# A masked top-25 neighbour maximum on Trainium2: one running maximum, a ring for the further items, and other places for three steps of group 0

## The chip, the cores and the metric

The kernel runs on one core of one Trainium2 chip. The metric is the device time of one execution in microseconds (us). Five engines with instruction streams of their own work beside each other: TensorE (PE; its weight loads are shown as PEld), VectorE (DVE), ScalarE (ACT), GpSimd (POOL) and SyncE (SP, which only issues DMAs here). They meet at semaphores: an instruction waits until a counter has reached a value, and a finished instruction raises one.

## The reference

```python
h = jnp.maximum(_layernorm(x, axis=-1), 0.0)          # x: (8, 1024, 128)
mask = adj != 0                                        # adj: (8, 1024, 1024)
pri = -jnp.arange(N)
vals, idx = top_k(where(mask, pri, -inf), 25)          # the first 25 neighbours of each node
feats = where(valid, h[idx], -inf)
agg = feats.max(axis=2)                                # maximum over them, per channel
agg = where(degree <= 25, maximum(agg, 0.0), agg)
out = x + relu(concat([h, agg]) @ W + b)
```

Every row of `adj` has its diagonal and a few more ones (a density of about 0.004), so a node has some five neighbours.

## The kernel before, in words

The 8 x 1024 nodes are worked in 16 groups (G) of 512. For a group, the mask is made 0 or 1 on ACT (`zero_one`, L435, four tiles per group, with the row sums as degrees), turned by DMA, and its columns are split into 8 chunks of 128 neighbours. PE multiplies each chunk by a triangle (`number`, L617, into `prefix`), which gives each neighbour its rank within the chunk; ACT copies the ranks to `rank` (`ranks`, L452). DVE makes one-hot picks from the ranks (`low_picks`, `high_picks`, `last_picks`), and PE gathers with them: a pick times `h` gives, for 512 nodes, the features of the neighbour of that rank. `h` is split into three bf16 parts (`hpart`; ACT makes the first and second part, POOL the remainder and the third part, two groups, that is 8 chunks, to a slot), so every gather takes three matmuls of 512 columns.

A group has twelve such tiles (i = 0 to 11, TILES): tiles 0 to 7 have six matmuls, tiles 8 to 11 (`gather_high`) twelve. Each fills one of two PSUM buffers `got`, 1024 wide. The maxima are kept in `acc`. Before the change there are two running maxima, one for even and one for odd tiles: tiles 0 and 1 are copied into them (by ACT in `start_maxima`, L484; in group 0 by DVE, L893), tiles 2 to 11 are taken in by DVE (`maxima`, L898), and `join` (L923) folds twice: 1024 elements, then 512, into `agg`. PE may fill a `got` again once the tile before it there has been taken (`wait_taken`, L218, `free_tile`, L677).

Neighbours of a rank that these tiles don't cover are **further items**: (chunk, level) pairs, 31 in all, between none and five in a group. DVE sorts them into keys (`sort_keys`, L873). ACT walks the keys and makes a pick for each item with two operations (`select`, L524: |rank - level| and then relu(1 - it)), in a ring of four. PE walks the keys too (`further_items`, L235, from `gather_more`, L714), which reads each key from memory, takes chunk and level from it, and loops over the levels within. It uses half of `prefix` for each item in turn, and DVE takes each item into the maximum (`maxima_more`, L904). On PE the items stand between tile 10 and tile 11. I call the stretch from the end of tile 10 to the start of tile 11 an **item section**.

Small steps stand between the tiles: `row_of_degrees` (PE, L634, a transposed row of the largest degrees; `is_long`, L498, on ACT makes a flag of it, and `cut`, L655 and L882, reads that flag on PE and DVE and branches), `count_row` (PE, L642; it waits for `most_in_chunks`, L857, on DVE and for `over_room`, L508, on ACT, and both wait for POOL's `count_chunks`, L373), `turn_h` and `finish` (PE, L734 and L742; the product with `W`). The order of all of it is written out by hand, per engine, in the loops at L570 (ACT), L764 (PE) and L949 (DVE).

Of the kernel before, what the change touches and what calls it, by code (L numbers as in the profile page):

```python
# [43 lines left out]
def gnn_layer(nc, x, adj, w, b, out):  # L44
# [8 lines left out]
    OWN = TILES - 2  # L53
# [8 lines left out]
    with ctx:  # L62
# [16 lines left out]
        pick_more = sb("pick_more", [P, SEL, GN], BF16)  # L79
        xs = sb("xs", [P, XB, NT, C], F32)  # L80
# [4 lines left out]
        acc = sb("acc", [P, 2, 2, PAIR, GN], F32)  # L85
# [81 lines left out]
        joined = sem("joined")  # L167
# [63 lines left out]
        def chunks_with_more(eng, par):  # L231

            return eng.value_load(more[0:1, par, ACTIVE:ACTIVE + 1], min_val=0, max_val=NQ)

        def further_items(eng, par, active, item):  # L235

            with eng.If(active):
                with eng.Fori(0, active) as t:
                    key = eng.value_load(more[0:1, par, bass.ds(t, 1)], min_val=0, max_val=2 * NQ * (P - STATIC + 1) + 2 * NQ - 1)
                    first = STATIC - (key // NQ) % 2  # L240
                    with eng.Fori(0, key // (2 * NQ)) as level:
                        item(key % NQ, level + first)
                eng.nop()
# [190 lines left out]
        def _(act):  # L434
# [89 lines left out]
            def select(g):  # L524
# [5 lines left out]
                act.wait_ge(rank_dve, HQ)  # L530

                def item(chunk, level):
# [3 lines left out]
                    wait_apart(act, more_got, s + 1)  # L536
                    nc.scalar.activation(off_by[:, bass.ds(s % 2, 1), :], rank[:, g % 2, bass.ds(chunk, 1), :], ACT.Abs,  # L537
# [6 lines left out]
                further_items(act, g % 2, chunks_with_more(act, g % 2), item)  # L544
# [17 lines left out]
            for t in range(NT):  # L562
                zero_one(1, t)
            over_room(0)
            second_part(1)
            for t in range(NT):
                zero_one(2, t)
            is_long(1)

            for k in range(G):  # L570
                for n in range(2 if k > 0 else 0):
                    start_maxima(k, n)
# [37 lines left out]
        def _(pe):  # L610
# [23 lines left out]
            def row_of_degrees(g):  # L634
# [4 lines left out]
                wait(pe, levels_done, max(g - 1, min(g, 1)))  # L639
                nc.tensor.matmul(small[0:1, DEGREES:DEGREES + P], degree_most[:, 0:1], id_f[:], start=True, stop=True).then_inc(degree_row, 1)  # L640

            def count_row(g):  # L642
# [3 lines left out]
                pe.wait_ge(degree_read, min(g + 2, G) if g > 0 else 1)  # L646
# [67 lines left out]
            def gather_more(k):  # L714

                pe.wait_ge(more_done, k + 1)
                active = chunks_with_more(pe, k % 2)
                pe.wait_ge(rank_done, NQ * min(k + 2, G))

                def item(chunk, level):  # L720
                    d = pe.snap(further, min_val=0, max_val=G * NQ * P)

                    pe.wait_ge(sel_done, d + 3)
                    pe.wait_ge(more_max, d + 1)
                    for part in range(PARTS):
                        last = nc.tensor.matmul(prefix[:, bass.ds(d % PAIR, 1), :].rearrange("p o n -> p (o n)"),  # L726
                                                hpart[:, (k // 2) % 2, bass.ds(chunk, 1), part, :].rearrange("p o c -> p (o c)"),
                                                pick_more[:, bass.ds(d % SEL, 1), :], start=(part == 0), stop=(part == PARTS - 1))
                    last.then_inc(more_got, 1)
                    pe.reg_add(further, further, 1)  # L730

                further_items(pe, k % 2, active, item)

            def turn_h(g):  # L734

# [28 lines left out]
            for k in range(G):  # L764
# [3 lines left out]
                for i in range(TILES):  # L768
# [4 lines left out]
                    if i == 1:  # L773
                        count_row(k)
# [251 lines left out]
```

## Time and profile before

| | |
|---|---|
| median of 3 runs | 520.01 us (519.58 to 520.1) |
| the profiled execution | 518.01 us, span 516.1 us |
| PE busy | 455.9 us, 88% of the span |
| DVE busy | 388.0 us, 75% |
| ACT busy | 288.2 us, 56% |
| POOL busy | 151.5 us, 29% |
| mean granted TensorE clock | 0.964 of full |

The profile is one execution, taken by the hardware profiler. Times are microseconds from the span's start unless marked ns. A row of the timeline gives the start, the duration, the engine, the source line, the operation, what it writes and reads, how many instructions are merged, and in brackets the idle time of that engine just before it with what ended that. Matmuls overlap in the pipeline, so the ends that are shown for them are modelled.

### The profile page before, as it was taken

What the parts mean: (1) busy time and instruction counts of PE and PEld (TensorE: products, weight loads), DVE (VectorE), ACT (ScalarE), POOL (GpSimd) and SP (SyncE); (2) the same over time, 40 slices, a digit from 0 to 9 for tenths busy, and PEclk for the clock granted to TensorE, in tenths of its full rate; (3) what the DMA queues carried; (4) which work ended last, traced back from release to release, by engine and by line L of the source; (5) the groups of instructions that cost most, each with busy time, mean ns of one, the idle gap of its engine ahead of it and who ended that gap; (6) DMA issues with size and microseconds to landing.
All of it is one profiled execution on the core that took longest, in us unless ns stands there. A gap on an engine that the chain in (4) does not pass through costs nothing.

```text
span 516.1 us, 8523 instructions
## 1 busy us (share of the span) xinstructions
PE 455.9 (88%) x2155; PEld 214.0 (41%) x2206; DVE 388.0 (75%) x661; ACT 288.2 (56%) x526; POOL 151.5 (29%) x269
## 2 busy tenths in 40 slices
PE   0549999999979799996998989989999999999983
PEld 0114453544335244442443534444444545454532
DVE  1528887898848658986696868868889898888742
ACT  5747765665676657467367664767474655242210
POOL 2242333333203313333230333212433333332200
PEclk9979999999989989998999999999999999999986
DMA  8999645565253262812635336263725040000000
GB/s 247 323 295 275 152 168 99 188 88 195 47 127 121 41 204 54 223 57 46 196 82 116 132 62 207 60 130 122 198 85 82 23 83 21 2 22 2 21 1 20
DMA packets 94403, 59.60 MB, mean 115 GB/s; under 512 B 69521, under 2 KB 86162, under 8 KB 94354
## 3 DMA queue, kind: packets, MB, share of 16 engines
q1 hardware_dynamic: 94354, 59.00, 43.8%
q8 instruction: 25, 0.41, 0.3%
q14 instruction: 24, 0.20, 0.1%
HBM read 37.88 MB, written 4.19 MB: 82 GB/s over the span
## 4 chain that ended last, share of the span: by engine, by line
PE 68%; issue 12%; DVE 10%; DMA 4%; ACT 2%; POOL 1%; ACTq 1%; DVEq 1%; SPq 1%; POOLq 0%
PE got L686 50%; PE prefix L631 6%; DVE acc L902 6%; PE misc L754 3%; DVE pick_low L832 3%; PE prefix L726 3%; PE misc L755 3%; DVE acc L916 2%; DMA adj_i<-in_adj_dram 2%; DMA last_row<-rank 1%; PE misc L739 1%; PE misc L750 1%; PE small L640 1%; DMA maskT<-adj_a 1%; ACT off_by L537 1%
## 5 line engine op out<-in xcount | busy, mean ns | idle before, releaser
L902 DVE TENSOR_TENSOR acc<-acc,got 128x1024 f32<-128x1024 f32 x160 | 194.9, 1218 | 66.5 <-PE got L686 64.6
L686 PE MATMUL got<-pick_low,hpart 128*128 128x512 bf16 x746 | 187.0, 385 | 4.5 <-DVE pick_low L832 1.5
L686 PE MATMUL got<-pick_high,hpart 128*128 128x512 bf16 x757 | 174.6, 387 | 1.4 <-issue 0.5
L686 PEld LDWEIGHTS got<-pick_high,hpart 128*128 128x128 bf16 x768 | 76.1, 100 | 97.2 <-issue 11.2
L686 PEld LDWEIGHTS got<-pick_low,hpart 128*128 128x128 bf16 x768 | 73.2, 99 | 93.4 <-issue 10.8
L457 ACT CAST rank<-prefix 128x1024 bf16<-128x1024 f32 x60 | 60.5, 1008 | 36.8 <-PE prefix L631 21.6
L444 ACT ACTIVATE adj_a<-adj_i 128x1024 bf16<-128x1024 uint32 x64 | 67.1, 1048 | 1.1 <-DMA adj_i<-in_adj_dram 0.6
L490 ACT COPY acc<-got 128x1024 f32<-128x1024 f32 x30 | 30.4, 1012 | 57.8 <-PE got L686 57.2
L380 POOL TENSOR_SCALAR above<-last_row 16x256 bf16<-16x256 bf16 x16 | 17.5, 1096 | 135.1 <-DMA last_row<-rank 135.1
L832 DVE TENSOR_SCALAR pick_low<-rank 128x2048 bf16<-128x2048 bf16 x64 | 56.1, 899 | 0.0
L358 POOL TENSOR_TENSOR hpart<-hrest,hpart 128x512 bf16<-128x512 f32 x16 | 18.6, 1160 | 119.9 <-ACT hpart L482 119.9
L726 PE MATMUL prefix<-pick_more,hpart 128*128 x77 | 25.9, 416 | 21.7 <-DVE acc L916 15.7
L631 PE MATMUL prefix<-maskT,tri_rank 128*128 128x512 bf16 x127 | 40.0, 394 | 4.9 <-DMA maskT<-adj_a 3.2
L916 DVE TENSOR_TENSOR acc<-acc,prefix 128x512 f32<-128x512 f32 x31 | 21.3, 688 | 24.5 <-PE prefix L726 17.7
L537 ACT ACTIVATE off_by<-rank,level_neg x31 | 22.4, 722 | 27.8 <-issue 21.8
L522 ACT ACTIVATE y<-misc 128x512 f32<-128x512 f32 x16 | 9.6, 597 | 48.3 <-PE misc L755 48.3
L847 DVE TENSOR_SCALAR pick_high<-rank,third_level 128x1024 bf16<-128x1024 bf16 x64 | 36.3, 567 | 0.0
L354 POOL TENSOR_TENSOR hrest<-h,hpart 128x512 f32<-128x512 f32 x16 | 18.5, 1153 | 52.9 <-ACT hpart L478 52.9
L390 POOL TENSOR_TENSOR y<-y,xs 128x512 f32<-128x512 f32 x16 | 20.2, 1260 | 30.4 <-ACT y L522 30.4
L840 DVE TENSOR_SCALAR pick_high<-rank 128x2048 bf16<-128x2048 bf16 x32 | 26.1, 817 | 3.7 <-issue 3.7
L754 PE MATMUL misc<-w_t,hT 128*128 128x128 f32 x128 | 27.4, 297 | 0.0
L540 ACT ACTIVATE pick_more<-off_by,one_t x31 | 22.4, 722 | 7.3 <-ACT off_by L537 7.3
(86 smaller groups left out, 392.0 us busy)
## 6 DMA issues: line engine op xcount, KB each, us to landing
adj_i<-in_adj_dram SPq DMA_DIRECT2D x15, 2048.0 KB, 8.5
out_dram<-y SPq DMA_DIRECT2D x16, 256.0 KB, 2.4
xs<-in_x_dram SPq DMA_DIRECT2D x14, 256.0 KB, 3.0
adj_i<-in_adj_dram SPq DMA_DIRECT2D x4, 512.0 KB, 6.7
maskT<-adj_a SPq DMA_TRANSPOSE x64, 3.3
xs<-in_x_dram SPq DMA_DIRECT2D x1, 512.0 KB, 9.7
last_row<-rank SPq DMA_DIRECT2D x32, 4.0 KB, 1.7
w_t<-in_L_gnn_W_dram SPq DMA_DIRECT2D x1, 128.0 KB
```

Of the source, the lines that this page charges most:

```text
L444: nc.scalar.activation(adj_a[:, g % 2, t, :], adj_i[:, g % 2, t, :].bitcast(U32), ACT.Sign, accum_out=degree[:, g % 4, t:t + 1]).then_inc( ...
L457: nc.scalar.copy(rank[:, g % 2, PAIR * i:PAIR * (i + 1), :], prefix[:]).then_inc(rank_done, PAIR)
L490: nc.scalar.copy(acc[:, k % 2, n, :, :], got[n][:]).then_inc(started, 1)
L537: nc.scalar.activation(off_by[:, bass.ds(s % 2, 1), :], rank[:, g % 2, bass.ds(chunk, 1), :], ACT.Abs, bias=level_neg[:, bass.ds(level, 1) ...
L631: nc.tensor.matmul(prefix[:, q % PAIR, :], tri_rank[:], maskT[:, g % 2, q, :], start=True, stop=True).then_inc(prefix_done, 1)
L686: made = nc.tensor.matmul(bank, hpart[:, (k // 2) % 2, chunk, part, :], pick[:, level, chunk, :], start=(first and part == 0), stop=(last ...
L726: last = nc.tensor.matmul(prefix[:, bass.ds(d % PAIR, 1), :].rearrange("p o n -> p (o n)"), hpart[:, (k // 2) % 2, bass.ds(chunk, 1), part ...
L754: nc.tensor.matmul(o, hT[:, g % 2, t * P:(t + 1) * P], w_t[:, 0, :], start=False, stop=False)
L832: v.tensor_scalar(pick_low[:, level, HQ * half:HQ * (half + 1), :], rank[:, g % 2, HQ * half:HQ * (half + 1), :], MARK + level, None, ALU. ...
L847: v.tensor_scalar(pick_high[:, 1, :, :].rearrange("p (c r) n -> p c r n", c=2)[:, :, r, :], rank[:, g % 2, :, :].rearrange("p (c r) n -> p ...
L902: v.tensor_tensor(acc[:, k % 2, i % 2, :, :], acc[:, k % 2, i % 2, :, :], got[i % 2][:], ALU.max).then_inc(max_done, 1)
L916: v.tensor_tensor(acc[:, k % 2, 0, 0, :], acc[:, k % 2, 0, 0, :], prefix[:, bass.ds(d % PAIR, 1), :].rearrange("p o n -> p (o n)"), ALU.ma ...
```

## The change

It has three parts. (1) One running maximum for all tiles: only tile 0 of a group is copied, tiles 1 to 11 are taken in by DVE, and the 1024-wide fold is gone. (2) For each further item ACT copies the chunk's three parts of `h` into a ring of four (`part_more`) beside the pick, and PE reads ring slots in one loop over the number of items. ACT alone walks the keys. (3) In group 0, PE's count row goes from tile 1 to tile 4, the degree row of group 1 from tile 3 to tile 2 and that of group 2 from tile 4 to tile 5; DVE's reduction for the count row goes from tile 0 to tile 3, the sorting of keys from tile 4 to tile 7; ACT makes the second part of `h` of group 1 in the middle of the four `zero_one` of group 1, and `is_long(1)` ahead of those of group 2.

```diff
-    OWN = TILES - 2
+    OWN = TILES - 1
+        part_more = sb("part_more", [P, SEL, PARTS, C], BF16)
-        acc = sb("acc", [P, 2, 2, PAIR, GN], F32)
+        acc = sb("acc", [P, 2, PAIR, GN], F32)
...
         def wait_taken(eng, k, i):
-            if i < 2:
-                eng.wait_ge(started, 2 * k + i + 1)
+            if i == 0:
+                eng.wait_ge(started, k + 1)
             else:
-                eng.wait_ge(max_done, OWN * k + i - 1)
+                eng.wait_ge(max_done, OWN * k + i)
...
-            def start_maxima(k, n):
-                act.wait_ge(got_done, TILES * k + n + 1)
+            def start_maxima(k):
+                act.wait_ge(got_done, TILES * k + 1)
                 wait(act, agg_done, k - 1)
-                nc.scalar.copy(acc[:, k % 2, n, :, :], got[n][:]).then_inc(started, 1)
+                nc.scalar.copy(acc[:, k % 2, :, :], got[0][:]).then_inc(started, 1)
...
                 act.wait_ge(rank_dve, HQ)
+                act.wait_ge(split_pool, 2 * (g - g % 2 + 2))
                 def item(chunk, level):
                     wait_apart(act, sel_done, s + 1)
                     wait_apart(act, more_got, s + 1)
+                    nc.scalar.copy(part_more[:, bass.ds(s % SEL, 1), :, :].rearrange("p o n c -> p (o n c)"),
+                                   hpart[:, (g // 2) % 2, bass.ds(chunk, 1), :, :].rearrange("p o n c -> p (o n c)"))
...
             for t in range(NT):
                 zero_one(1, t)
+                if t == 1:
+                    second_part(1)
             over_room(0)
-            second_part(1)
+            is_long(1)
             for t in range(NT):
                 zero_one(2, t)
-            is_long(1)
...
-                active = chunks_with_more(pe, k % 2)
+                total = items_of(pe, k % 2)
                 pe.wait_ge(rank_done, NQ * min(k + 2, G))
-                further_items(pe, k % 2, active, item)
+                with pe.If(total):
+                    with pe.Fori(0, total) as _:
+                        d = pe.snap(further, min_val=0, max_val=G * NQ * P)
+                        pe.wait_ge(sel_done, d + 3)
+                        pe.wait_ge(more_max, d + 1)
+                        for part in range(PARTS):
+                            last = nc.tensor.matmul(prefix[:, bass.ds(d % PAIR, 1), :].rearrange("p o n -> p (o n)"),
+                                                    part_more[:, bass.ds(d % SEL, 1), part, :].rearrange("p o c -> p (o c)"),
+                                                    pick_more[:, bass.ds(d % SEL, 1), :].rearrange("p o n -> p (o n)"),
+                                                    start=(part == 0), stop=(part == PARTS - 1))
+                        last.then_inc(more_got, 1)
+                        pe.reg_add(further, further, 1)
+                    pe.nop()
...
-                cut_at = 0 if k > 0 else 4
+                cut_at, count_at, degree_at = (0, 1, 4) if k > 0 else (4, 4, 5)
-                    if i == 1:
+                    if i == count_at:
                         count_row(k)
-                    if i == 3 and k == 0:
+                    if i == 2 and k == 0:
                         row_of_degrees(1)
-                    if i == 4 and k + 2 < G:
+                    if i == degree_at and k + 2 < G:
                         row_of_degrees(k + 2)
...
             def join(k):
-                a = acc[:, k % 2]
                 wait_taken(dve, k, TILES - 1)
-                v.tensor_tensor(a[:, 0], a[:, 0], a[:, 1], ALU.max).then_inc(joined, 1)
-                dve.wait_ge(joined, k + 1)
-                v.tensor_tensor(agg[:, k % 2, :], a[:, 0, 0], a[:, 0, 1], ALU.max).then_inc(agg_done, 1)
+                v.tensor_tensor(agg[:, k % 2, :], acc[:, k % 2, 0, :], acc[:, k % 2, 1, :], ALU.max).then_inc(agg_done, 1)
...
-                cut_at = 0 if k > 0 else 3
+                cut_at, count_at, sort_at = (0, 1, 4) if k > 0 else (4, 4, 7)
                 for i in range(TILES):
-                    if k == 0 and i < 2:
-                        first_maxima(i)
-                    if i > 1:
+                    if k + i == 0:
+                        first_maxima()
+                    if i > 0:
                         maxima(k, i)
                     if i == 0:
-                        if k == 0:
-                            most_in_chunks(0)
                         high_picks(k, 0)
-                    if i == 1:
-                        if k == 0:
+                    if k == 0:
+                        if i == 1:
                             most_degree(1)
+                        if i == 3:
+                            most_in_chunks(0)
+                        if i == cut_at:
+                            cut(1)
+                    if i == count_at:
                         count_of_chunks(k)
                     if i == 2:
                         high_picks(k, 1)
                         if k + 2 < G:
                             moments_of_tiles(k + 2)
                             most_degree(k + 2)
+                    if i == max(3, count_at):
                         last_picks(k, 0)
-                        if k == 0:
-                            cut(1)
-                    if i == 4:
+                    if i == sort_at:
                         sort_keys(k)
```

## Rows read from the trace of the kernel before

**Rows 1.** Page, parts 1 and 4: engines' busy time; the chain by engine.

```profile
PE 455.9 (88%) x2155; PEld 214.0 (41%) x2206; DVE 388.0 (75%) x661; ACT 288.2 (56%) x526; POOL 151.5 (29%) x269
...
PE 68%; issue 12%; DVE 10%; DMA 4%; ACT 2%; POOL 1%; ACTq 1%; DVEq 1%; SPq 1%; POOLq 0%
```

**Rows 2.** Groups of instructions by line: count | busy us, mean ns | idle before, releaser.

```profile
L902 DVE TENSOR_TENSOR acc<-acc,got 128x1024 f32<-128x1024 f32 x160 | 194.9, 1218 | 66.5 <-PE got L686 64.6
...
L490 ACT COPY acc<-got 128x1024 f32<-128x1024 f32 x30 | 30.4, 1012 | 57.8 <-PE got L686 57.2 <-remote 0.5
...
L478 ACT CAST hpart<-h 128x512 bf16<-128x512 f32 x16 | 9.9, 618 | 0.5
```

**Rows 3.** Timeline, VectorE at the boundary of groups 7 and 8.

```profile
282.55 0.69 DVE L840 TENSOR_SCALAR pick_high<-rank 128x2048 bf16<-128x2048 bf16 x1 [0.23 <-issue]
...
283.82 1.22 DVE L902 TENSOR_TENSOR acc<-acc,got 128x1024 f32<-128x1024 f32 x1 [0.42 <-PE got L686]
```

**Rows 4.** Busy time in the eight item sections with two or more items: stretch, length, engines.

```profile
271.70:276.10 4.40, 2.57 (x12) 0.92 (x11) 2.99 (x4) 4.24 (x10) 1.16 (x1) 1.00 0.00 0
...
sum 46.40, PE 24.09 PEld 8.70 DVE 26.52 ACT 34.54 POOL 7.04; mean PE 3.01 PEld 1.09 DVE 3.32 ACT 4.32 POOL 0.88
```

**Rows 5.** Timeline of item sections: four items (group 3), then three items (group 7).

```profile
142.70 0.72 ACT L540 ACTIVATE pick_more<-off_by,one_t  x1 [0.23 <-ACT off_by L537]
...
145.05 0.26 PEld L726 LDWEIGHTS prefix<-pick_more,hpart 128*128 x2 [2.14 <-issue]
...
267.51 0.72 ACT L537 ACTIVATE off_by<-rank,level_neg  x1 [0.39 <-ACT pick_more L540]
...
268.47 0.72 ACT L540 ACTIVATE pick_more<-off_by,one_t  x1 [0.23 <-ACT off_by L537]
...
270.87 0.72 ACT L537 ACTIVATE off_by<-rank,level_neg  x1 [1.68 <-issue]
...
273.92 0.69 DVE L916 TENSOR_TENSOR acc<-acc,prefix 128x512 f32<-128x512 f32 x1 [0.56 <-PE prefix L726]
...
275.15 0.81 PE L726 MATMUL prefix<-pick_more,hpart 128*128 x3 [1.72 <-DVE acc L916]
```

**Rows 6.** Timeline of group 0, all engines.

```profile
24.47 3.62 PE L686 MATMUL got<-pick_low,hpart 128*128 128x512 bf16 x8 [0.22 <-issue]
...
34.26 0.42 POOL L386 TENSOR_TENSOR in_both<-clipped 16x128 bf16<-16x128 bf16 x1
...
35.29 0.30 ACT L516 ACTIVATE over_pair<-pair_of,over_sum 16x4 bf16<-16x4 f32 x1
...
35.76 4.18 PE L686 MATMUL got<-pick_low,hpart 128*128 128x512 bf16 x12
...
36.17 1.15 POOL L358 TENSOR_TENSOR hpart<-hrest,hpart 128x512 bf16<-128x512 f32 x1 [1.50 <-ACT hpart L482]
...
40.08 0.18 ACT L444 ACTIVATION_READ_ACCUMULATOR adj_a<-adj_i 128x1 f32 x1
...
40.18 1.47 PE L686 MATMUL got<-pick_low,hpart 128*128 128x512 bf16 x6
...
40.77 0.20 ACT L506 ACTIVATE long_i<-excess_sum 1x1 int32<-1x1 f32 x1
...
42.28 0.59 PE L631 MATMUL prefix<-maskT,tri_rank 128*128 128x512 bf16 x2 [0.63 <-issue]
...
45.28 1.46 PE L686 MATMUL got<-pick_low,hpart 128*128 128x512 bf16 x6
```

**Rows 7.** Busy time by stretch of four us; behind POOL the granted clock.

```profile
32.00:36.00 4.00, 0.62 (x6) 0.36 (x7) 2.27 (x5) 1.20 (x4) 2.50 (x3) 0.50 0.99 210
```

**Rows 8.** Timeline of the tail, VectorE and PE.

```profile
505.03 1.22 DVE L926 TENSOR_TENSOR acc<-acc 128x1024 f32<-128x1024 f32 x1
...
506.29 0.69 DVE L929 TENSOR_TENSOR agg<-acc 128x512 f32<-128x512 f32 x1
...
510.71 0.63 PE L755 MATMUL misc<-w_t,agg 128*128 128x128 f32 x2
```

More of the change, by code:

```diff
@@ L229, in wait_apart, with items_of @@
             eng.sem_inc(passed, 1)
[L231 to L243, printed above, removed]
+        def items_of(eng, par):
+            return eng.value_load(more[0:1, par, TOTAL:TOTAL + 1], min_val=0, max_val=NQ * P)
         @block.sync
@@ L542, in item @@
                     act.reg_add(sel, sel, 1)
-                further_items(act, g % 2, chunks_with_more(act, g % 2), item)
+                active = act.value_load(more[0:1, g % 2, ACTIVE:ACTIVE + 1], min_val=0, max_val=NQ)
+                with act.If(active):
+                    with act.Fori(0, active) as t:
+                        key = act.value_load(more[0:1, g % 2, bass.ds(t, 1)], min_val=0, max_val=2 * NQ * (P - STATIC + 1) + 2 * NQ - 1)
+                        first = STATIC - (key // NQ) % 2
+                        with act.Fori(0, key // (2 * NQ)) as level:
+                            item(key % NQ, level + first)
+                    act.nop()
             sel = act.alloc_register("act_sel")
@@ L563, in _ @@
                 zero_one(1, t)
+                if t == 1:
+                    second_part(1)
             over_room(0)
-            second_part(1)
+            is_long(1)
             for t in range(NT):
                 zero_one(2, t)
-            is_long(1)
             for k in range(G):
-                for n in range(2 if k > 0 else 0):
-                    start_maxima(k, n)
+                if k > 0:
+                    start_maxima(k)
                 if k == 0:
@@ L638, in row_of_degrees @@
                 wait(pe, degree_read, g)
-                wait(pe, levels_done, max(g - 1, min(g, 1)))
+                wait(pe, levels_done, g - 1)
                 nc.tensor.matmul(small[0:1, DEGREES:DEGREES + P], degree_most[:, 0:1], id_f[:], start=True, stop=True).then_inc(degree_row, 1)
@@ L645, in count_row @@
                 pe.wait_ge(most_done, g + 1)
[L646 removed]
+                pe.wait_ge(degree_read, min(g + 2, G))
                 for c in range(2):
@@ L716, in gather_more @@
                 pe.wait_ge(more_done, k + 1)
-                active = chunks_with_more(pe, k % 2)
+                total = items_of(pe, k % 2)
                 pe.wait_ge(rank_done, NQ * min(k + 2, G))
[L720 to L730, printed above, removed]
-                further_items(pe, k % 2, active, item)
+                with pe.If(total):
[11 more added lines that the diff above has]
+                    pe.nop()
             def turn_h(g):
@@ L891, in cut, with first_maxima @@
                 dve.nop()
-            def first_maxima(n):
-                dve.wait_ge(got_done, n + 1)
-                v.tensor_copy(acc[:, 0, n, :, :], got[n][:]).then_inc(started, 1)
+            def first_maxima():
+                dve.wait_ge(got_done, 1)
+                v.tensor_copy(acc[:, 0, :, :], got[0][:]).then_inc(started, 1)
             def maxima(k, i):
                 dve.wait_ge(got_done, TILES * k + i + 1)
-                wait_taken(dve, k, i - 2)
-                v.tensor_tensor(acc[:, k % 2, i % 2, :, :], acc[:, k % 2, i % 2, :, :], got[i % 2][:], ALU.max).then_inc(max_done, 1)
+                wait_taken(dve, k, i - 1)
+                v.tensor_tensor(acc[:, k % 2, :, :], acc[:, k % 2, :, :], got[i % 2][:], ALU.max).then_inc(max_done, 1)
             def maxima_more(k):
                 dve.wait_ge(more_done, k + 1)
-                total = dve.value_load(more[0:1, k % 2, TOTAL:TOTAL + 1], min_val=0, max_val=NQ * P)
+                total = items_of(dve, k % 2)
                 wait_taken(dve, k, TILES - 2)
@@ L974, in _ @@
                             moments(k + 2)
+                    if i == max(3, count_at):
                         last_picks(k, 0)
-                        if k == 0:
-                            cut(1)
-                    if i == 4:
+                    if i == 4 and k + 2 < G:
+                        scale_bias(k + 2)
+                    if i == sort_at:
                         sort_keys(k)
-                        if k + 2 < G:
-                            scale_bias(k + 2)
                     if i == 6:
```

3 lines of the change are left out of this document (1 added, 2 removed).

## The prediction

> **What bounds the kernel now.** I read the page's busy shares first, then the chain that ended last. PE is busy 88% of the span, DVE 75%, ACT 56%, and 68% of the chain is PE [rows 1]. So TensorE's work sets the time, and a change counts where it makes PE wait less or more. Three places have PE waiting: the item sections (from the end of tile 10 to the start of tile 11), group 0, and the tail. In the eight sections with two or more items PE is busy 24.1 of 46.4 us, so it idles 22.3 us [rows 4]. In group 0 it stands still between 28.1 and 35.8 [rows 6]. At the end PE waits for the two folds of DVE [rows 8]. Elsewhere one group follows the other with PE nearly dense.
>
> **Part 1: one running maximum.** Each group gives up one PSUM copy on ACT (1012 ns [rows 2]) and the 1024-wide fold on DVE (1.22 us [rows 8]), and gains one maximum on DVE (1218 ns [rows 2]). DVE's sum per group stays: 1.22 added, 1.22 removed. What decides is the order at the group boundary. There DVE now does both folds and reaches the first picks at 282.55, while ACT takes tile 1 of the next group [rows 3]. After, with one fold out, the picks stand at about 281.35 to 282.0, the maximum of tile 1 at 282.0 to 283.2, the counts to 283.5. The maximum of tile 2 starts at 283.82, after 0.42 us of waiting for PE [rows 3]: it still can. PE wants tile 1's bank back for tile 3, later still. So I cost this at 0 in 15 of 16 boundaries; cover is that 0.3 us of DVE. Without it the difference of the two evictions, 0.21 us x 15 = 3.1 us, would be the price; the other bound is 0, since PE, not DVE, paces these stretches. ACT's 1.0 us per group is off the path: it waits for PE before these copies (57.8 us in all) [rows 2].
> In the tail the fold is on the path: 505.03 to 506.29, all of PE's last work behind it [rows 8]. Removing it gives **-1.26 us**. The last products then start 1.26 us sooner after PE's last tile and may or may not still find the high clock; they take some 4.3 us behind the last fold (506.98 to 511.34) as the trace shows them [rows 8]; at the higher clock, half of that: the bounds are -1.2 and -3.4.
>
> A rule speaks against this part. The trace has ACT take 1012 ns and DVE 1218 ns for the same 128x1024 from PSUM [rows 2]. The Trainium skill, "VectorE: DVE Perf Modes", section Specifications, says that VectorE sits closer to SBUF and ScalarE closer to PSUM, which would leave PSUM eviction with ACT. The trace agrees on the two durations; by the rule the sum would be 3.1 us longer, by the rows it is not, because the fold goes.
>
> **Part 2: items.** For each of 31 items ACT now copies the chunk's parts (384 columns) into a ring, and PE runs one loop with no key to decode. What PE's decoding costs now: with a new chunk, the next item's weights load at 145.05, 2.14 us of idle weight loads behind the last item's, although ACT's mask was ready at 143.42 [rows 5]. After, three things can end last.
> First, the prefix bank: a third item needs the maximum of the first, which ends at 274.61, 2.9 us after tile 10's end at 271.7, where that section begins [rows 4]; PE starts 0.54 later, at 275.15 [rows 5]. So a third item starts at 3.45, and the section with three items takes about 4.1 us (0.65 of matmuls, then the loop's end).
> Second, ACT's mask: an item starts about 0.55 after it. From one item to the next of a new chunk ACT takes 3.36 us (267.51 to 270.87), 1.68 of it idle in its own control; within a chunk only 0.39 is idle [rows 5].
> Third, PE's own loop, of the order of 1.2 us, which neither of the others leaves visible.
> The copy delays each mask. Between a mask and the next item's first operation ACT now waits 0.39 us (two waits and addresses), and 0.23 us before the mask (one wait, two addresses) [rows 5]. A plain copy of 512 columns takes 618 ns [rows 2], so 384 about 0.5. Then: 0.25 of addresses, 0.5 of copy under which the next addresses run, instead of 0.39: **0.36 us per item**. Bounds: 0.1 (the copy wholly under other work) and 0.24 + 0.62 = 0.86 (nothing overlaps). I take 0.36, since the trace shows ACT's addresses running under its operations.
> With 0.36 per item, delays adding up, the eight sections of 2, 4, 5, 4, 3, 3, 4, 3 items become 1.5, 7.1, 9.2, 6.8, 4.1, 4.1, 5.6, 4.1 = 42.5 us instead of 46.4 [rows 4]. The last masks decide those with four and five (142.70 + 0.72 in the first of four, plus four delays, plus 0.55), the bank those with three. **-3.9 us**. Every 0.1 us on the copy moves this by about 2 us, as five sections end on ACT: the bounds are -5.5 at 0.1 to 0.2 and +4 at 0.75. PE's idle stretches in the sections stay alike, so for the clock there I add nothing, and 2 us to either side of the range.
>
> **Part 3: group 0.** Now PE does tiles 0 and 1, then waits for the count row, whose last input is ACT's over_pair, done 35.59, and resumes at 35.76 with tile 2 [rows 6]. After, the count row stands behind tile 4, so tiles 2 and 3 run at once, to about 31.2. Tile 4 needs the third part of h of group 1. ACT writes its second part early, but POOL reaches the third part only behind the counting (34.26 + 0.42 = 34.68), so it ends 1.15 later, at 35.85. PE resumes with tile 4 where it now resumes with tile 2, 4.2 us ahead of the 40.18 of now [rows 6].
> This is then given back. DVE's order in group 0 is: maximum of tile 2, picks, statistics, degree maximum of group 2, then maximum of tile 3, and **behind it** the reduction that feeds the count row. The degree maximum waits for the row sums of group 2, which ACT finishes at 40.26 [rows 6]. ACT makes these behind over_pair; the second part's copy between them goes away and the two short operations of the long test come in, so they end at 40.3 to 40.4 again. Then DVE: degree maximum 40.5, maximum of tile 3 to 41.7, the reduction to 42.05. PE, through with tile 4 at 38.5 (twelve matmuls of tile 2 and 3 took 4.18 from 35.76), stands until 42.1. Count row, then the long test's value must be read and branched on, which now shows as 1.3 us from the test's end at 40.97 to 42.28, 0.63 of it idle. Number matmuls at 43.6 (42.28 now), tile 5 at 44.1, degree row 0.3 behind it instead of ahead, tile 6 at 46.55 against 45.28 [rows 6]: **+1.3 us**.
> On top stands the clock. After PE's stop at 28.1 the granted clock is 0.50 in 32 to 36 [rows 7], that is 1.2 GHz. Eight matmuls at the kernel's start take 3.62 us, 0.45 each; at 2.4 GHz six take 1.46 with the last one's tail [rows 6]. Now PE pays that for about one tile: the twelve from 35.76 take 4.18, some 1.4 too long. After, it idles 31.2 to 35.9 and again 38.5 to 43.6, so two starts are slow. The second one costs 0 if the clock holds, about 1.4 if it comes back as now, 2.6 if as at the start: I take **+2.0**. Group 0: +3.3, bounds +1.0 and +4.8.
>
> **Sum.** -1.26 - 3.9 + 3.3 = -1.9 us on the profiled 518.01 us (span 516.1 and 1.9 around). The median of the runs shown is 520.01; the same difference gives 518.2. This measurement can tell about 0.2% from no change, 1.04 us: the forecast lies just beyond.
>
> **Rivals.**
> *The ring costs more than the loop gives (slower).* The copy sits in the one chain, ACT's, that ends the five sections with a fresh chunk last. At 0.55 us per item the gain of part 2 is gone; at 0.7 it is a loss of 3 us, and with group 0's 3.3 and the tail's -1.3 the time is 525, at 0.6 it is 523. For it: 618 ns for a plain copy, and 1.68 us before a new chunk's operation, so ACT's own control is not quick. Against it: ACT's addresses run under its operations. Chance 0.24.
> *VectorE's longer eviction shows.* If the 0.21 us x 15 are not covered, 3.1 more: 521.3. This is what the Trainium skill's rule ("VectorE: DVE Perf Modes", Specifications) would come to. Against it: DVE waits for PE 66.5 us before its maxima [rows 2]. 0.04.
> *Group 0 gains.* If ACT's row sums of group 2 are ready when DVE asks, the 4.2 us stay: 520.0 - 1.3 - 3.9 - 4.2 = 510.6. Against it: they stand behind over_pair in ACT's order, and that waits for POOL until 34.7. 0.10.
> *Nothing shows.* The sections are paced by the banks and ACT's chain, so the loop's decoding was not the limit, and group 0 takes what the tail gives: 520.0. For it: one item's start after DVE's maximum is 0.54 either way. 0.14.
>
> **How the numbers follow.** The forecast has 0.48; its own range is 516.0 to 520.2, of which 0.34 is faster and 0.14 within 0.2%. With 0.10 for group 0's gain and 0.02 of the empty case: faster 0.46. Same: 0.14 + 0.10 = 0.24. Slower: 0.24 + 0.04 + 0.02 = 0.30. The range leaves out the far ends of both outer rivals: 513.0 to 524.0.
>
> **What would show it.** Group 0: PE resumes with tile 4 near 35.9, idles again until about 42.1 with the release from DVE's reduction, tile 6 near 46.5 or later. If PE has no second wait, part 3 is wrong. Items: masks 0.36 us later per item; fresh-chunk weights less than 2.5 us apart; sections summing to about 42.5. If a mask comes 0.55 or more later, part 2 is wrong. Boundaries: a group without items as long as before. Tail: the last products about 2.1 us after PE's last tile, not 3.3.

## The result: faster by 2.7%, and the profile after

The changed kernel takes **505.44 us** (median of 4 runs, 504.92 to 506.58) against 519.8 of the kernel before beside it (519.14 to 520.1): a ratio of 0.9728, with a 95% interval from 0.9708 to 0.9749. The profiled execution takes 505.19 us, its span 503.2. The forecast was 518.2 with a range from 513.0 to 524.0. Its sign was right, its size was not.

The span fell by 12.9 us. By stretch: group 0 took 2.6 more (group 1's first matmul starts at 62.20 instead of 59.60), the eight item sections 8.2 less, the tail from tile 11 of group 15 to the last product 4.9 less, and what is left of groups 1 to 15 2.4 less.

The page after, the lines that answer [rows 1]: busy time, and the chain that ended last by engine.

```profile
PE 449.2 (89%) x2155; PEld 211.7 (42%) x2205; DVE 381.4 (76%) x660; ACT 289.7 (58%) x542; POOL 151.1 (30%) x269
...
PE 69%; issue 10%; DVE 8%; DMA 4%; ACT 4%; ACTq 2%; POOL 1%; SPq 1%; DVEq 1%; POOLq 0%
```

PE is still the bound, with 6.7 us less busy time for the same matmuls: its mean granted clock is 0.978, where it was 0.964.

The groups of instructions by line, after; they answer [rows 2], and show the ring's copy. (count | busy us, mean ns | idle before, releaser)

```profile
L904 DVE TENSOR_TENSOR acc<-acc,got 128x1024 f32<-128x1024 f32 x176 | 213.9, 1215 | 68.5 <-PE got L687 66.4
...
L480 ACT COPY acc<-got 128x1024 f32<-128x1024 f32 x15 | 15.2, 1012 | 34.0 <-PE got L687 33.8
...
L528 ACT COPY part_more<-hpart x31 | 15.9, 512 | 19.0 <-issue 11.6 <-ACT pick_more L533 4.3 <-PE prefix L728 2.6
L530 ACT ACTIVATE off_by<-rank,level_neg x31 | 22.4, 722 | 0.0
L533 ACT ACTIVATE pick_more<-off_by,one_t x31 | 22.4, 722 | 6.2 <-ACT off_by L530 6.2
```

And two groups of the kernel before in the same view, ACT's two operations of an item there.

```profile
L537 ACT ACTIVATE off_by<-rank,level_neg x31 | 22.4, 722 | 27.8 <-issue 21.8 <-PE prefix L726 4.0 <-ACT pick_more L540 2.1
L540 ACT ACTIVATE pick_more<-off_by,one_t x31 | 22.4, 722 | 7.3 <-ACT off_by L537 7.3
```

Read these together. Before, ACT stood idle 27.8 + 7.3 us around the 31 items. After, it spends 15.9 us on copies and stands idle 19.0 + 6.2. The copies cost 15.9 + 25.2 - 35.1 = 6.0 us, **0.19 us per item**, not 0.36: most of each copy lies where ACT stood still before.

The item sections after, in the view of [rows 4] (stretch, length, busy time of PE, PEld, DVE, ACT, POOL with instruction counts, granted clock, DMA): two of the eight, and the sum over all; below it the sum with the edges at the weight loads that begin and end each section.

```profile
140.50:145.90 5.40, 2.87 (x10) 1.15 (x12) 3.70 (x5) 4.12 (x8) 0.00 (x0) 1.00 0.00 0
...
266.40:270.30 3.90, 2.30 (x11) 0.87 (x9) 3.03 (x4) 3.67 (x8) 0.33 (x1) 1.00 0.00 0
...
sum 38.10, PE 21.22 PEld 8.45 DVE 25.50 ACT 28.27 POOL 0.76; mean PE 2.65 PEld 1.06 DVE 3.19 ACT 3.53 POOL 0.09
...
sum 37.64, PE 20.79 PEld 8.21 DVE 25.23 ACT 27.92 POOL 0.68; mean PE 2.60 PEld 1.03 DVE 3.15 ACT 3.49 POOL 0.08
```

The first row is group 3's, with four items (6.84 us before), the second group 7's, with three (4.40 [rows 4]). The sum was 46.40 [rows 4] and is 38.10. Both have edges rounded outward to tenths. With edges at the weight loads it was 45.83 and is 37.64, so 8.2 less; the sums of the experiments below have such edges and are held against 37.64.

The timeline of these two sections after; it answers [rows 5].

```profile
142.71 0.51 ACT L528 COPY part_more<-hpart  x1 [0.88 <-PE prefix L728]
...
143.74 0.35 PEld L728 LDWEIGHTS prefix<-pick_more,part_more 128*128 x3 [2.06 <-issue]
...
144.12 0.72 ACT L533 ACTIVATE pick_more<-off_by,one_t  x1 [0.20 <-ACT off_by L530]
...
145.31 0.35 PEld L728 LDWEIGHTS prefix<-pick_more,part_more 128*128 x3 [1.21 <-issue]
...
265.57 0.51 ACT L528 COPY part_more<-hpart  x1 [1.28 <-issue]
266.06 0.72 ACT L530 ACTIVATE off_by<-rank,level_neg  x1
...
269.72 0.82 PE L728 MATMUL prefix<-pick_more,part_more 128*128 x3 [1.60 <-DVE acc L918]
```

At a new chunk ACT's copy begins after 1.28 us of idle time and the item's first operation 0.49 later, 1.77 in all, where it was 1.68 [rows 5]. The last item of group 3 loads its weights 1.57 us behind the one before it (2.52 before), 0.47 behind its mask: PE now waits for the mask, no longer for its own decoding.

Group 0 after, timeline of PE and of one DVE instruction, to be held against [rows 6].

```profile
35.06 2.74 PE L687 MATMUL got<-pick_low,hpart 128*128 128x512 bf16 x6 [4.41 <-POOL hpart L348]
41.24 0.26 PE L649 MATMUL small<-id_f,most 16*1 16x16 f32 x4 [3.44 <-DVE most L863]
...
42.53 1.01 PE L632 MATMUL prefix<-maskT,tri_rank 128*128 128x512 bf16 x2 [0.91 <-issue]
43.33 2.77 PE L687 MATMUL got<-pick_low,hpart 128*128 128x512 bf16 x6
...
47.88 1.46 PE L687 MATMUL got<-pick_low,hpart 128*128 128x512 bf16 x6
...
39.57 0.16 DVE L857 TENSOR_REDUCE degree_most<-degree 128x1 f32<-128x4 f32 x1 [8.12 <-ACT adj_a L434]
```

A stretch of four us there with its granted clock behind POOL, as in [rows 7].

```profile
36.00:40.00 4.00, 1.80 (x5) 0.34 (x3) 0.43 (x2) 3.54 (x8) 0.00 (x0) 0.50 0.99 371
```

PE stops twice, as forecast: for POOL's third part, then for DVE's reduction, which stands behind the degree maximum that waits 8.12 us for ACT's row sums. Between the two the granted clock is 0.50, that is 1.2 GHz; tile 5 still runs at it (2.77 us for six matmuls), and tile 6 starts 2.6 us later than before.

The timeline after: first VectorE at the boundary of groups 7 and 8, as in [rows 3], then the tail, as in [rows 8].

```profile
275.99 0.69 DVE L842 TENSOR_SCALAR pick_high<-rank 128x2048 bf16<-128x2048 bf16 x1 [0.63 <-PE got L687]
276.60 1.21 DVE L904 TENSOR_TENSOR acc<-acc,got 128x1024 f32<-128x1024 f32 x1
...
491.20 2.75 PE L687 MATMUL got<-pick_high,hpart 128*128 128x512 bf16 x12
...
494.04 1.22 DVE L904 TENSOR_TENSOR acc<-acc,got 128x1024 f32<-128x1024 f32 x1 [1.72 <-PE got L687]
495.30 0.69 DVE L927 TENSOR_TENSOR agg<-acc 128x512 f32<-128x512 f32 x1
...
498.02 0.39 PE L757 MATMUL misc<-w_t,agg 128*128 128x128 f32 x2
```

DVE still waits for PE at the boundary, so the maximum of tile 1 costs nothing there. In the tail the fold is gone, and everything runs at 2.4 GHz: tile 11 takes 2.75 us (4.44 before, in a row shown with the last experiment), two products 0.39 where they took 0.63 [rows 8].

### The profile page after: what moved, and what is told of

It reads as the page before. It is cut to its first block, busy times and chain, and to the rows that moved or that the text cites. A ratio compares the mean times of both kernels' runs of the same rounds, so it can differ in the third digit from the quotient of the medians.

```text
span 503.2 us, 8411 instructions
## 1 busy us (share of the span) xinstructions
PE 449.2 (89%) x2155; PEld 211.7 (42%) x2205; DVE 381.4 (76%) x660; ACT 289.7 (58%) x542; POOL 151.1 (30%) x269
## 4 chain that ended last, share of the span: by engine, by line
PE 69%; issue 10%; DVE 8%; DMA 4%; ACT 4%; ACTq 2%; POOL 1%; SPq 1%; DVEq 1%; POOLq 0%
PE got L687 51%; PE prefix L632 6%; DVE acc L904 6%; PE misc L756 3%; PE misc L757 3%; PE prefix L728 2%; DMA last_row<-rank 2%; DMA adj_i<-in_adj_dram 2%; PE misc L741 1%; ACT off_by L530 1%; PE misc L752 1%; ACT adj_a L434 1%; DVE pick_low L834 1%; PE small L641 1%; DVE acc L918 1%
## 5 line engine op out<-in xcount | busy, mean ns | idle before, releaser
L904 DVE TENSOR_TENSOR acc<-acc,got 128x1024 f32<-128x1024 f32 x176 | 213.9, 1215 | 68.5 <-PE got L687 66.4
L687 PE MATMUL got<-pick_high,hpart 128*128 128x512 bf16 x757 | 171.1, 381 | 0.7
L834 DVE TENSOR_SCALAR pick_low<-rank 128x2048 bf16<-128x2048 bf16 x64 | 53.2, 853 | 0.0
L728 PE MATMUL prefix<-pick_more,part_more 128*128 x77 | 23.6, 392 | 16.9 <-DVE acc L918 12.6
L849 DVE TENSOR_SCALAR pick_high<-rank,third_level 128x1024 bf16<-128x1024 bf16 x64 | 35.9, 560 | 0.0
L480 ACT COPY acc<-got 128x1024 f32<-128x1024 f32 x15 | 15.2, 1012 | 34.0 <-PE got L687 33.8
L528 ACT COPY part_more<-hpart x31 | 15.9, 512 | 19.0 <-issue 11.6
L756 PE MATMUL misc<-w_t,hT 128*128 128x128 f32 x128 | 26.4, 288 | 0.0
L458 ACT ACTIVATE h<-xs,nmr,rstd 128x128 f32<-128x128 f32 x64 | 26.2, 480 | 0.2 <-ACT rank L447 0.2
```

Source lines behind the costliest of these rows:

```text
L458: nc.scalar.activation(h32[:, g % 2, t, :], xs[:, g % XB, t, :], ACT.Relu, bias=nmr[:, t:t + 1], scale=rstd[:, t:t + 1]).then_inc(h_done, 1)
L687: made = nc.tensor.matmul(bank, hpart[:, (k // 2) % 2, chunk, part, :], pick[:, level, chunk, :], start=(first and part == 0), stop=(last ...
L756: nc.tensor.matmul(o, hT[:, g % 2, t * P:(t + 1) * P], w_t[:, 0, :], start=False, stop=False)
L834: v.tensor_scalar(pick_low[:, level, HQ * half:HQ * (half + 1), :], rank[:, g % 2, HQ * half:HQ * (half + 1), :], MARK + level, None, ALU. ...
L849: v.tensor_scalar(pick_high[:, 1, :, :].rearrange("p (c r) n -> p c r n", c=2)[:, :, r, :], rank[:, g % 2, :, :].rearrange("p (c r) n -> p ...
L904: v.tensor_tensor(acc[:, k % 2, :, :], acc[:, k % 2, :, :], got[i % 2][:], ALU.max).then_inc(max_done, 1)
```

## The experiments

All are variants of the changed kernel unless said otherwise; the kernel before took 519.5 and 520.0 us beside them.

**Group 0 in its old order** (parts 1 and 2 stay).

```diff
-                cut_at, count_at, degree_at = (0, 1, 4) if k > 0 else (4, 4, 5)
+                cut_at, count_at, degree_at = (0, 1, 4) if k > 0 else (4, 1, 4)
...
-                cut_at, count_at, sort_at = (0, 1, 4) if k > 0 else (4, 4, 7)
+                cut_at, count_at, sort_at = (0, 1, 4) if k > 0 else (3, 1, 4)
...
-                if t == 1:
-                    second_part(1)
             over_room(0)
-            is_long(1)
+            second_part(1)
```

> The changed kernel with group 0 in the order of before (part 3 undone), parts 1 and 2 kept. Theory A (group 0's new order costs 2.6 us, as group 1's first matmul at 62.20 against 59.60 shows; the gain is elsewhere): 502.8 us, between 501.5 and 504. Rival B (the new order is where much of the gain is, and the late start of group 1 is paid back later): 509 us or more.

Measured: **501.63 us** (500.44 to 502.49), ratio 0.9653 (0.9622 to 0.9685). Part 3 costs 3.8 us here; group 1 starts 1.9 us sooner than in the changed kernel, and the low clock behind group 4's section is gone as well. That the new order as it stands makes group 0 shorter is out.

**PE walks the keys again, no ring** (part 2 undone): `gather_more`, `further_items` and `select` as before.

```diff
-                    nc.scalar.copy(part_more[:, bass.ds(s % SEL, 1), :, :]...
...
-                with pe.If(total):
-                    with pe.Fori(0, total) as _:
+                active = chunks_with_more(pe, k % 2)
+                further_items(pe, k % 2, active, item)
```

> The changed kernel with part 2 undone: no ring, no copy on ACT, PE walks the keys in two loops again; one running maximum and group 0's new order kept. Theory A (the item sections' 8.3 us are PE's walking of the keys, and the clock falls oftener because of the longer stops): 505.4 + 8 + about 3 = 516.5 us, between 513 and 519. Rival C (the loop was not the limit; the single running maximum frees the banks sooner and that shortens the sections): 506 to 508 us.

Measured: **514.3 us** (514.2 to 522.4), ratio 0.9902 (0.9867 to 0.9937). The sections sum to 45.80 us again. Part 2 is worth 8.9 us, and 8.2 of it lies in the sections (45.80 against 37.64).

**Two maxima again** (part 1 undone): two buffers in `acc`, two copies by ACT, `join` with both folds.

```diff
-    OWN = TILES - 1
+    OWN = TILES - 2
...
-                if k > 0:
-                    start_maxima(k)
+                for n in range(2 if k > 0 else 0):
+                    start_maxima(k, n)
```

> The changed kernel with part 1 undone: two running maxima and both folds again, ring and group 0's order kept. Theory A (the fold matters in the tail alone, 1.26 us, and the rest of the tail's 4.9 us was the clock's): 506.7 us, up to 508 where the clock falls in the tail. Rival C (the single maximum carries the gain): 512 us or more.

Measured: **510.59 us** (508.55 to 513.75), ratio 0.9836 (0.9784 to 0.9889). Part 1 is worth 5.2 us, not 1.26. The profile has 2.7 us of it in the tail (the fold and a lower clock) and 3.25 in group 6, where ACT's masks come later and the clock falls behind the section, which it does not in the changed kernel. Neither theory had the number.

**DVE's degree maximum of group 2 behind tile 4** in group 0, the cause named for PE's second stop.

```diff
                             moments_of_tiles(k + 2)
-                            most_degree(k + 2)
+                            if k > 0:
+                                most_degree(k + 2)
...
                     if i == 4 and k + 2 < G:
                         scale_bias(k + 2)
+                        if k == 0:
+                            most_degree(2)
```

> The changed kernel, but in group 0 DVE takes group 2's degree maximum behind tile 4 and not behind tile 2, so that the maximum of tile 3 and the reduction for the count row no longer stand behind ACT's row sums of group 2. Theory A (that wait is PE's second stop in group 0, 37.7 to 41.24, and the slow clock follows from it): 3.5 to 5 us less than the changed kernel, 500.5 to 502. Rival D (something else holds PE until then, the long test's flag or the masks of group 1): no change, 505.4.

Measured: **499.65 us** (498.37 to 500.73), ratio 0.9623 (0.9589 to 0.9657). PE's timeline in this kernel:

```profile
35.00 2.74 PE L687 MATMUL got<-pick_low,hpart 128*128 128x512 bf16 x6 [4.31 <-POOL hpart L348]
37.67 0.26 PE L649 MATMUL small<-id_f,most 16*1 16x16 f32 x4
...
42.29 1.46 PE L687 MATMUL got<-pick_low,hpart 128*128 128x512 bf16 x6
```

The second stop is gone, tile 6 starts 5.6 us sooner, and the version beats both kernels. In the profile group 1 starts 5.6 us sooner than in the changed kernel (56.60) and 3.7 sooner than with group 0 in its old order. So the new order held a gain that one misplaced wait took away. The times say so less sharply: 499.65 against 501.63 with the old order, in ranges that just overlap. And not all of the 5.8 us is the stop: the low clock behind group 4's section is gone too, worth some 2 us, which other stretches give back in part.

**The ring stays, PE walks the keys** (the copy without the loop).

```diff
-                with pe.If(total):
-                    with pe.Fori(0, total) as _:
+                def item(chunk, level):
...
+                further_items(pe, k % 2, active, item)
```

> The changed kernel with one thing put back: PE walks the keys in its two loops again, while ACT still copies each item's parts into the ring and PE reads the ring. It separates the copy from the loop; both ran away together in the experiment with all of part 2 undone (514.3 us). Theory A (PE's decoding of a new chunk was the limit of the item sections, and the copy on ACT hides): 514.3 again, 513.5 to 515.5; the eight sections sum to 45.5 to 47.5 us, weights of a new chunk load some 2.4 us behind the item before. Theory B (the copy costs 0.3 us or more per item and the loop gave more than shows): 516.5 to 519, sections above 49 us. Theory C (PE gains by reading the ring, not by the loop): 505 to 509, sections of 38 to 41 us.

Measured: **515.77 us** (10 runs, 513.29 to 519.01), ratio 0.9935 (0.9903 to 0.9967). The sum over its eight sections:

```profile
sum 44.07, PE 22.69 PEld 8.41 DVE 26.03 ACT 33.95 POOL 3.56; mean PE 2.84 PEld 1.05 DVE 3.25 ACT 4.24 POOL 0.44
```

Of the 8.2 us that the sections gain, the loop gives 6.4 (44.07 against 37.64) and the ring 1.7 (45.80 to 44.07). The 1.7 I put down to the plainer address of a ring slot: on PE nothing else differs between the two runs. ACT copies as in the changed kernel, and no section lengthens. Theory A holds by the sections, though they are 1.4 us shorter than it had. The time alone would not decide between A and B: it lies a little above A's range, since in the profiled run the clock falls behind the sections of groups 3 and 8 as well.

**The copy twice**, into a buffer that nothing reads.

```diff
+                    nc.scalar.copy(part_twin[:, bass.ds(s % SEL, 1), :, :].rearrange("p o n c -> p (o n c)"),
+                                   hpart[:, (g // 2) % 2, bass.ds(chunk, 1), :, :].rearrange("p o n c -> p (o n c)"))
```

> The changed kernel with each item's parts copied a second time by ACT, into a buffer that nothing reads: what the ring costs ACT (one copy took 512 ns) is doubled, all else stands. Read from the changed kernel's trace: the masks of the last items stand 0.47 us ahead of PE's matmuls in three sections (groups 3, 4 and 6: four, five and four items), have 0.75 us of room in group 9 and 0.7 in group 8, and wait for nothing in groups 1, 7 and 15. Theory A (each copy delays the next mask by its whole 0.5 us, and ACT's mask decides where there is no room): +2.0, +2.5, +2.0, +1.3 and +0.8, so 8.6 us in the sections and 514 in all, 512 to 517. Theory B (a copy lies beside ACT's address work and costs 0.1 to 0.2 us per item, as the first one seemed to): 506 to 508.5. Theory C (the bank, not ACT, paces all items from the third on): 505 to 506.

Measured: **514.58 us** (512.91 to 515.78), ratio 0.9907 (0.9876 to 0.9939). ACT's timeline in group 3 of this kernel, then the sum over its eight sections:

```profile
143.20 0.51 ACT L529 COPY part_more<-hpart  x1 [0.87 <-ACT pick_more L536]
143.62 0.51 ACT L531 COPY part_twin<-hpart  x1
144.03 0.72 ACT L533 ACTIVATE off_by<-rank,level_neg  x1
```

```profile
sum 43.15, PE 21.07 PEld 8.34 DVE 25.27 ACT 32.84 POOL 0.00; mean PE 2.63 PEld 1.04 DVE 3.16 ACT 4.11 POOL 0.00
```

The time is Theory A's, the way there only in part. A second copy starts 0.42 us behind the first, and the masks of group 3 come 0.32, 0.67, 0.83 and 1.16 us later against tile 10, some 0.3 per item. So a copy that finds little idle time costs nearly what the prediction took for the first one. The sections lengthen by 5.5 us (37.64 to 43.15), not 8.6; most of the rest is the clock, which now falls behind group 3's and group 6's sections as well. The Trainium skill, "ScalarE: Activation LUTs", section "What ACT_TABLE_LOAD costs", gives 186 ns and 0.833 ns per column for an operation with immediate scale and bias, and an overlap of about 93 ns back to back. For 384 columns that is an estimate of 506 ns, and 0.41 from start to start; the rows show 512 ns and 0.42, so the trace agrees.

**Degree maximum later, and POOL's third part ahead of the counting.**

```diff
             rest_of_h(1)
+            third_part(1)
             count_chunks(0)
             for k in range(G):
-                if k + 1 < G:
+                if 0 < k and k + 1 < G:
...
```

> The changed kernel with DVE's degree maximum of group 2 behind tile 4 (499.65 us by itself), and POOL's third part of h of group 1 ahead of its counting. In the run with the first step alone PE still stood 4.3 us, from 30.7 to 35.0, for that third part, and ran tile 4 at the low clock (2.74 us). Theory A (the wait for the third part is the whole of that stop): tile 4 follows tile 3 at about 30.7; the count row still comes behind ACT's over_pair at 34.8, so PE stops once more from 32.2 to 34.9; tile 5 starts near 36 instead of 38.8, group 1 near 53.8 instead of 56.6: 497 us, 496 to 498. Rival B (what stands behind the count row, the transposed mask of group 1 for the numbers or the picks of tile 5, comes no sooner): group 1 starts within 0.5 us of 56.6 and the time stays at 499 to 500.5. Rival C (the counting starts later on POOL and the count row with it): slower than 500.5.

Measured: **500.36 us** (498.6 to 502.9), ratio 0.9642 (0.9586 to 0.9697): nothing over the run with the first step alone. Two lines of its timeline say why:

```profile
35.91 0.25 PE L650 MATMUL small<-id_f,most 16*1 16x16 f32 x4 [2.67 <-ACT excess L494]
...
40.37 0.18 DVE L825 RECIPROCAL rstd<-std 128x4 f32<-128x4 f32 x1 [2.64 <-ACT std L452]
```

Tile 4 does follow tile 3 at once. But PE then waits 2.67 us for ACT before the count row, and DVE stops at its reciprocal until ACT, busy with the four `zero_one` of group 2, has made the deviation. Rival B holds in the time and in kind, another wait ends last; but group 1 starts at 57.59, 1.0 us later than with the first step alone, where Rival B had it within 0.5.

**Part 1 alone** (the kernel before with one running maximum; no ring, old order).

> The kernel before with part 1 alone: one running maximum, no ring, group 0 in its old order. Taken out of the changed kernel, part 1 was worth 5.2 us, of which the fold in the tail is 1.26; the rest went with a lower clock. Theory A (part 1 gives the fold; the clock of the tail hangs on PE's idle time in the item section of group 15, which stays as before): 1.3 to 2 us, so 517.5 to 518.6, with tile 11 of group 15 at the low clock (some 4.5 us). Theory B (part 1 by itself is worth 5 us, whatever the items do): 513.5 to 515.5, with the tail at the high clock. Theory C (without the shorter sections nothing is left of it, VectorE's longer evictions take the fold's gain): 519 to 521.

Measured: **514.4 us** (10 runs, 513.71 to 519.39), ratio 0.9921 (0.9889 to 0.9952): Theory B's number. Where it comes from is the point. The item section of group 15 and tile 11 behind it, first in the kernel before, then here:

```profile
494.92:499.21 4.29, 2.00 (x8) 0.87 (x9) 2.60 (x3) 0.00 (x0) 0.00 (x0) 1.00 0.00 0
499.21:503.70 4.49, 4.44 (x12) 1.50 (x12) 0.69 (x1) 0.00 (x0) 0.00 (x0) 0.62 0.01 4
```

```profile
495.10:499.38 4.28, 2.00 (x8) 0.87 (x9) 2.60 (x3) 0.00 (x0) 0.00 (x0) 1.00 0.00 0
499.38:502.20 2.82, 2.75 (x12) 1.10 (x12) 0.69 (x1) 0.00 (x0) 0.00 (x0) 1.00 0.02 6
```

The section is the same, 4.29 and 4.28 us with 2.00 of PE busy, and tile 11 is the same twelve matmuls. Yet tile 11 runs at a granted clock of 0.62 in one and 1.00 in the other. With part 2 undone it runs in 2.75 us too, behind a section of 4.29. So the tail's gain is neither the fold alone nor shorter items. The same holds behind group 3: with sections as long as before, neither this kernel nor the one with part 2 undone has the low clock there that the kernel before has.

## Why the prediction was wrong, point by point

The forecast for the span was -1.9, the result -12.9. Of the 11.0 between them 4.3 lie in the sections, 3.6 in the tail, 2.4 in what is left of the groups and 0.7 in group 0.

**Part 2, -3.9 forecast, -8.2 measured: a term mis-sized.** The step that failed is "0.36 us per item", the price of the copy on ACT's chain of masks. It set the copy against the 0.39 us of idle time within a chunk and let the rest push each mask. At a new chunk the idle time is 1.68 us [rows 5]; the copy starts after 1.28 of it, and the item's first operation follows without idle time, so there the copy adds 0.09. The rows by line give 0.19 per item. The forecast charged four such delays, 1.44 us, to the last mask of groups 3 and 6 and, as its 9.2 us come out, five or 1.8 to that of group 4. Counted from the section's first weight load, these masks came 0.06, 0.85 and 0.96 us later than before: 2.8 us less than charged, out of 4.3 missing. The sensitivity was about right: 2 us per 0.1 us forecast, 5.5 us for some 0.33 with the copy twice, so 1.7. What is left is spread, 0.5 us at most in any section. In group 3, for one, tile 11's weights come 0.60 us behind the last item's (145.31 to 145.91), where it was 0.92 (145.05 [rows 5] to 145.97). The bank's bound on a third item, forecast at 3.45 us, came at 3.3 (269.72, in the section from 266.4), and PE's loop took about 1.2, as forecast (group 9, whose fourth mask was ready early). The split run shows the mechanism as forecast: PE's decoding was the limit.

**The clock: no term where one was needed.** "PE's idle stretches in the sections stay alike, so for the clock there I add nothing" was wrong in its premise (they shrank) and in its rule (the stop alone does not settle the clock); the clock got 2 us of range there and no term. Before, the granted clock fell behind the sections of groups 3, 4 and 6; after, behind group 4's alone. That is the 2.4 us outside the sections, and part of the sections' gain too. That the shorter stops brought it is not shown: behind group 3 the low clock is gone in two kernels whose sections are as long as before.

**The tail, -1.26 forecast, -4.9 measured.** The fold is there as forecast (maximum, then at once the last fold). The bounds reached to -3.4 for faster products only; that tile 11 itself ran at 1.2 GHz, 4.44 us for what takes 2.75, stood in the trace and I did not look at it. Tile 11 gave 1.7 us, the products 2.0 (506.98 to 511.34 before, 496.05 to 498.41 after), the fold 1.26.

**Group 0, +3.3 forecast, +2.6 measured: the path right, step by step.** Tile 4 at 35.06 (35.9), the count row at 41.24 behind DVE's reduction (42.1), the numbers at 42.53 (43.6), one more tile at the low clock. The sizes were less good, and their errors partly cancel: the numbers came 0.25 us later than before, not 1.3, and from there to tile 6 the low clock took 2.35, not 2.0. The run with the degree maximum moved shows the cause of the second stop: without that wait it is gone, and group 1 starts 5.6 us sooner.

**Boundaries, 0 forecast, 0 measured.** Groups without items take 26.2 to 26.5 us before and 26.2 to 26.4 after (group 14 25.8 in both). DVE waits 68.5 us for PE before its maxima (66.5 [rows 2]), and the price of its longer eviction does not show. The Trainium skill ("VectorE: DVE Perf Modes", Specifications) says that VectorE sits closer to SBUF and ScalarE closer to PSUM. The durations agree: a plain copy of 128x1024 from PSUM takes DVE 1.22 us in group 0 of the kernel before, and ACT 1.01 [rows 2]; but here the difference costs nothing.

**The rivals.** "The ring costs more" rested on 0.55 us or more per item; even a second copy does not cost that. "Nothing shows" is out by the run with part 2 undone. "Group 0 gains" failed in this kernel and came true once the degree maximum stood later.

**The parts do not add.** Part 1 alone gave 5.6 us against the kernel before beside it, and taken out cost 5.2; part 2 taken out cost 8.9; part 3 taken out gave 3.8. That is -10.3 to -10.7 against -14.4. I put the rest down to the clock, since the sets of low stretches differ from kernel to kernel; that is argued, not shown.

## What to carry to other kernels

Before you charge an added operation on an engine's chain, look at what the engine does in the gap it goes into: by the rows by line, 15.9 us of copies cost 6.0 because idle time took the rest, and a second set of copies, for which less idle time was left, cost some 0.3 us each instead of 0.19. When a late instruction on an in-order engine waits, list what stands behind it and who waits for that: one reduction moved by two tiles took 5.8 us off the time, with 5.6 of it in the group where it stood. And read the granted clock of every stretch behind a PE stop before you call a stop's length its price: some 6 of the 12.9 us here were clock (3.7 in the tail, 2.4 behind the sections), and group 0 lost 2.35 to it.

## What the runs showed of the hardware

The length of PE's stop did not decide whether the clock fell. Group 4's section, five items, PE alone: first the changed kernel, then the one with group 0 in its old order; below each, the stretch from the section's start to group 5.

```profile
172.21 1.46 PE L728 MATMUL prefix<-pick_more,part_more 128*128 x6
175.27 0.82 PE L728 MATMUL prefix<-pick_more,part_more 128*128 x3 [1.60 <-DVE acc L918]
176.49 0.98 PE L728 MATMUL prefix<-pick_more,part_more 128*128 x3 [0.41 <-issue]
179.47 1.46 PE L728 MATMUL prefix<-pick_more,part_more 128*128 x3 [2.00 <-ACT pick_more L533]
...
172.00:184.65 12.65, 8.64 (x29) 3.17 (x28) 5.04 (x7) 9.62 (x20) 1.16 (x1) 0.73 0.10 20
```

```profile
170.30 1.46 PE L727 MATMUL prefix<-pick_more,part_more 128*128 x6
173.37 0.82 PE L727 MATMUL prefix<-pick_more,part_more 128*128 x3 [1.60 <-DVE acc L917]
174.62 0.82 PE L727 MATMUL prefix<-pick_more,part_more 128*128 x3 [0.44 <-issue]
177.57 0.82 PE L727 MATMUL prefix<-pick_more,part_more 128*128 x3 [2.13 <-ACT pick_more L533]
...
170.09:180.60 10.51, 6.33 (x28) 2.59 (x27) 5.03 (x7) 8.17 (x17) 1.16 (x1) 1.00 0.00 0
```

The four starts lie at 0.21, 3.27, 4.49 and 7.47 us behind the section's start in one and at 0.21, 3.28, 4.53 and 7.48 in the other. In the first the clock falls behind stops of PE of 1.60 and 0.41 us: the fourth item already takes 0.98 us, the fifth 1.46, at 1.2 GHz, and the stretch is 2.1 us longer.

Nor did the place in the span decide. In the two kernels with the degree maximum later, alone and with POOL's third part early, group 4's section begins at 167.4 us in both, and its items start within 0.07 us of each other; in one the clock falls there, in the other not. The stretch from there to group 5, in this order:

```profile
167.38:177.88 10.50, 6.32 (x28) 2.56 (x27) 5.03 (x7) 8.16 (x17) 1.16 (x1) 1.00 0.00 0
```

```profile
167.38:180.11 12.73, 8.59 (x28) 3.17 (x27) 5.03 (x7) 9.63 (x20) 1.16 (x1) 0.73 0.11 20
```

One kernel varies too: the run with the ring and PE's walk took from 513.3 us at a mean granted clock of 0.979 to 519.0 at 0.962 in its ten runs.

The Trainium skill, "TensorE: Matmul & The Clock Gate", section "Part 1: The HAM clock gate (the "warmup" mystery)", says that the monitor behind the gate runs free of the kernel, so that the same kernel meets it at different moments. The equal sections above agree with that, but do not prove it. The same section puts the penalty of the ramp at a kernel's start under 1% of a typical span. Here the clock fell again and again within the span, and the ten runs of one kernel spread over 1.1%. What besides the stop's length decides stays open: repeated runs of one kernel with all sections shifted in time by busy work on PE would test it, and no run here measures that.
